# A Gelu mixture stage rebuilt: both sequences of a pair in one tile, the top-2 gate added in PSUM before Gelu

**Profile.** The page is one execution under the profiler, slowest core; times in us unless marked ns, Lnnn a source line. Parts: engine busy times, 40 slices in busy tenths (PEclk is TensorE's granted clock), DMA queues, the critical chain, the costliest instruction groups (busy, mean ns, idle before and its releaser), DMA issues. The chain is left out here.

```text
span 6787.0 us, 94591 instructions
## 1 busy us (share of the span) xinstructions
PE 5612.6 (83%) x30259; PEld 3940.1 (58%) x30259; DVE 3560.0 (52%) x5222; ACT 3199.1 (47%) x4844; POOL 2341.1 (34%) x1661
## 2 busy tenths in 40 slices
PE   2444464599999999999999999898644899979999
PEld 1122132477777777777777777688511333368888
DVE  3545522355555555555555555465543444467777
ACT  1332331366666666666666666444301344443443
POOL 6676500445445544554445444100032122200000
PEclk9676687799999999999999999999877899989999
DMA  1111122111111111111111111000001000010000
GB/s 36 33 35 27 31 73 98 56 53 46 47 49 50 50 48 48 45 54 45 49 49 47 52 47 36 29 19 28 18 28 62 29 19 19 19 36 9 19 19 12
DMA packets 201291, 265.99 MB, mean 39 GB/s; under 512 B 79840, under 2 KB 84320, under 8 KB 200448
## 3 DMA queue, kind: packets, MB, share of 16 engines
q1 hardware_dynamic: 182176, 243.94, 11.9%
q0 software_dynamic: 18688, 17.07, 1.3%
HBM read 203.15 MB, written 57.74 MB: 38 GB/s over the span
## 5 line engine op out<-in xcount | busy, mean ns | idle before, releaser
L1279 DVE TENSOR_REDUCE attn_nmax<-attn_logits 128x1 f32<-128x512 f32 x1024 | 705.5, 689 | 1284.0 <-PE attn_logits L1385 1279.3
L1385 PE MATMUL attn_logits<-attn_psi_high,attn_fq_high 128*128 128x512 f32 (+1 forms) x3072 | 1324.5, 431 | 64.5 <-POOL attn_psi_low L1100 56.0
L1100 POOL TENSOR_TENSOR attn_psi_low<-attn_psi,attn_psi_high 128x1536 fp32r<-128x1536 f32 x256 | 893.9, 3492 | 1231.5 <-ACT attn_psi_high L1177 1231.5
L1385 PE MATMUL attn_logits<-attn_psi_high,attn_fq_low 128*128 128x512 f32 (+1 forms) x3072 | 1213.1, 395 | 0.0
L1385 PE MATMUL attn_logits<-attn_psi_low,attn_fq_high 128*128 128x512 f32 (+1 forms) x3072 | 1212.0, 395 | 0.0
L1187 ACT ACTIVATE attn_prob<-attn_logits,attn_nmax 128x512 f32<-128x512 f32 x1024 | 701.1, 685 | 824.8 <-DVE attn_nmax L1279 823.3
L1385 PEld LDWEIGHTS attn_logits<-attn_psi_high,attn_fq_high 128*128 128x128 f32 (+1 forms) x3072 | 579.9, 189 | 327.3 <-issue 125.4
L1265 DVE SCALAR_TENSOR_TENSOR attn_psi<-attn_fk,attn_coef_c,attn_psi 128x512 f32<-128x512 f32 (+1 forms) x768 | 699.3, 938 | 101.8 <-POOL attn_fk L1080 52.3
L1385 PEld LDWEIGHTS attn_logits<-attn_psi_high,attn_fq_low 128*128 128x128 f32 (+1 forms) x3072 | 577.7, 188 | 133.8
L1385 PEld LDWEIGHTS attn_logits<-attn_psi_low,attn_fq_high 128*128 128x128 f32 (+1 forms) x3072 | 585.0, 190 | 106.2 <-issue 15.0
L1336 PE MATMUL attn_turning<-sb_params_attn,attn_prob 128*128 128x128 f32 x4096 | 617.1, 273 | 5.5 <-ACT attn_prob L1187 1.6
(11 more groups left out here) (393 smaller groups left out, 9001.5 us busy)
## 6 DMA issues: line engine op xcount, KB each, us to landing
attn_raw<-qk SPq DMA_DIRECT2D x128, 128.0 KB
attn_raw<-qk SPq DMA_DIRECT2D x128, 112.0 KB
tokens<-qkv_qkv SPq DMA_DIRECT2D x16, 768.0 KB, 3.4
attn_raw<-qk SPq DMA_DIRECT2D x128, 96.0 KB
attn_raw<-qk SPq DMA_DIRECT2D x128, 80.0 KB
token_emb<-hash_tables,token_idx POOLq DMA_INDIRECT x512, 2.4
qk<-qkv_qk SPq DMA_DIRECT2D x16, 512.0 KB
attn_raw<-qk SPq DMA_DIRECT2D x128, 64.0 KB
```

Source lines behind the costliest of these rows:

```text
L1100: nc.gpsimd.tensor_tensor(psi_lo[g % 2][:, :, :], psi[g % 2][:, :, :], psi_hi[g % 2][:, :, :].bitcast(F32), ALU.subtract).then_inc(psi_low ...
L1279: nc.vector.tensor_reduce(nmax[:, g % 2, t:t + 1], L[t][:, :], AX, ALU.max, negate=True).then_inc(maxes.sem, 1)
L1385: last = nc.tensor.matmul(L[t][:, :], a[n % 2][0:w, c, tt], b[g % 2][0:w, c, :], start=c == 0 and b is psi_hi and a is fq_high, stop=c == ...
```

**Starting point.**

| what | value |
|---|---|
| time, median of 3 runs | 6794.57 us (6783.82 to 6796.4) |
| profiled execution, its time | 6788.62 us |
| profiled execution, its span | 6787.0 us |
| first and last centering product of the Gelu stage (L1623), start | 4326.9, 4835.4 us |
| last sum with the residual (L1571), start | 4860.8 us |
| PE, DVE, ACT busy in 4600 to 4700 us | 92.75, 58.68, 48.48 us |
| PE clock granted in 4600 to 4700 us | 0.98 of full speed |
| PE, DVE, ACT busy over the span | 83%, 52%, 47% |

**Reference program.**

```python
def _L0_ffn_ref(x, Wg, bg, W1, b1, W2, b2):      # x: layernorm(h); E = 8, K = 2
    gate_scores = x @ Wg + bg
    _, idx = jax.lax.top_k(gate_scores, K)
    mask = jax.nn.one_hot(idx, E, dtype=x.dtype).sum(axis=-2)
    ...
    h = jax.nn.gelu(jnp.einsum('td,edh->teh', xf, W1) + b1[None], approximate=False)
    y = jnp.einsum('teh,ehd->ted', h, W2) + b2[None]
    out = jnp.einsum('ted,te->td', y, mf)
...
h = h + _L0_ffn_ref(_layernorm(h, axis=-1), L0_ffn_Wg, L0_ffn_bg, L0_ffn_W1, L0_ffn_b1, L0_ffn_W2, L0_ffn_b2)
```

**Patch.** The stage is written anew around single pairs. The up products are fp32, one for each sequence, on the two halves of the array's rows, and write into the two banks of one PSUM tile. Into the same banks a second product adds a far negative number (2^60 times -1) wherever the token did not choose the expert, so that Gelu gives zero there; Gelu takes both sequences, 1024 columns, at once. The down products have the weight as the stationary operand and all 512 tokens as the moving one, one half of the array's columns for each sequence, and add up over the eight experts in PSUM; the masking, the sum over experts and the final transposes on VectorE and TensorE are gone. A table of "missed" experts, turned on TensorE and copied once by VectorE, feeds the gate product and the bias product. Work is in two slots for each pair: four experts up of pair n-1, then the second four down of pair n-2; four experts up of pair n-1, then the first four down of the same pair. The norm, scores and ranks of pair n run between them. The class Count (a semaphore value i * per_round + per_round + j + 1) is in the kernel already.

In the diff the lines taken out of gelu_stage are left out, as they stand in the listing above.

```diff
--- before.py
+++ after.py
@@ -111,8 +111,8 @@
                  ("conv_b", P, HEADS), ("sel_b", 3 * HEADS, 3 * P), ("sel_c", 3 * HEADS, 3 * P),
                  ("sel_1", 3 * HEADS, P), ("last", P, 1), ("sel_r", P, P), ("wproj", P, 2 * D), ("bproj", P, 1),
                  ("eps", 3 * HEADS, 1)],
-        "gelu": [("cen2", P, P), ("avg2", P, P), ("ident", P, P), ("wg", P, 2 * NE), ("bg", P, NE),
-                 ("w1", P, NE * FH), ("b1", FH, NE), ("w2", FH, NE * P), ("b2", P, D), ("tri", P, NE * NE),
+        "gelu": [("cen2", P, P), ("avg2", P, P), ("ident", P, P), ("wg", P, 2 * NE), ("bg", P, NE), ("sel_mask", P, NE * P),
+                 ("w1", P, NE * FH), ("b1", FH, NE), ("w2", FH, NE * D), ("b2", P, 2 * D), ("tri", P, NE * NE),
                  ("eps", P, 1)],
         "ssm": [("cen2", P, P), ("avg2", P, P), ("lre", P, 1), ("lim", P, 1), ("lstep", P, 1), ("b_mine", P, D),
                 ("b_other", P, D), ("sgn", P, 1), ("c1", P, D), ("c2", P, D), ("neg1", P, 1), ("neg2", P, 1),
@@ -1436,254 +1436,273 @@
     nc.vector.tensor_scalar(mask[:, :, :], mask[:, :, :], 2.0, None, ALU.is_lt).then_inc(steps.mark("mask"), 1)
+def top2_missed(nc, done, step, score, ge, gt, rank, mask, tri):
+    a = score[:, :, :].rearrange("p n (e o) -> p n e o", o=1).to_broadcast((P, 2 * TB, NE, NE))
+    b = score[:, :, :].rearrange("p n (o e) -> p n o e", o=1).to_broadcast((P, 2 * TB, NE, NE))
+    def table(t):
+        return t.rearrange("p (o e f) -> p o e f", o=1, e=NE).to_broadcast((P, 2 * TB, NE, NE))
+    nc.vector.tensor_tensor(ge[:, :, :, :], b, a, ALU.is_ge)
+    nc.vector.tensor_tensor(gt[:, :, :, :], b, a, ALU.is_gt).then_inc(step, 1)
+    done(0)
+    nc.vector.tensor_tensor(ge[:, :, :, :], ge[:, :, :, :], table(tri), ALU.mult).then_inc(step, 1)
+    done(1)
+    nc.vector.tensor_tensor(ge[:, :, :, :], ge[:, :, :, :], gt[:, :, :, :], ALU.max).then_inc(step, 1)
+    done(2)
+    nc.vector.tensor_reduce(rank[:, :, :], ge[:, :, :, :], AX, ALU.add).then_inc(step, 1)
+    done(3)
+    nc.vector.tensor_scalar(mask, rank[:, :, :], 2.0, -1.0, ALU.is_lt, ALU.add).then_inc(step, 1)
+RANKS = 5
 def gelu_stage(nc, dram):
...
+    SLOT, QUAD = 2, NE // 2
+    TICKS, START = 2 * SLOT, 3 * SLOT
+    LOOPS = (PAIRS * SLOT - START) // TICKS
+    LAST = (PAIRS + 1) * SLOT + 1
+    FAR = float(2 ** 60)
     with ExitStack() as ctx:
...
+        def one(name, shape, dt=F32):
+            return ctx.enter_context(nc.sbuf_tensor(f"gelu_{name}", shape, dt))
+        def sb(name, shape, dt=F32, n=2):
+            return [one(f"{name}{k}", shape, dt) for k in range(n)]
         def sem(name):
             return nc.alloc_semaphore(f"gelu_{name}")
         params, par, params_loaded = load_params(nc, ctx, "gelu", dram)
...
+        x, xc, sq = one("x", [P, T]), one("xc", [P, T]), one("sq", [P, T])
+        xn = sb("xn", [P, T])
+        score, rank = one("score", [P, 2 * TB, NE]), one("rank", [P, 2 * TB, NE])
+        ge, gt = one("ge", [P, 2 * TB, NE, NE]), one("gt", [P, 2 * TB, NE, NE])
+        missed = one("missed", [P, 2 * TB, D])
+        sel = one("sel_far", [P, NE * P], F32R)
+        mt = sb("missed_turned", [P, T], F32R)
+        hid = sb("hid", [P, 2, T], n=NE)
+        resid, ho = one("resid", [P, T]), one("ho", [P, T])
+        U = [ctx.enter_context(nc.psum_tensor(f"gelu_up{k}", [P, 2, T], F32)) for k in range(2)]
+        O = [ctx.enter_context(nc.psum_tensor(f"gelu_out{k}", [P, T], F32)) for k in range(2)]
+        A = ctx.enter_context(nc.psum_tensor("gelu_spread", [P, T], F32))
+        R = ctx.enter_context(nc.psum_tensor("gelu_routed", [P, T], F32))
+        x_in, res_in, stored, ready, cleared = sem("x_in"), sem("residual_in"), sem("stored"), sem("select_ready"), sem("missed_cleared")
+        def count(name, per_pair):
+            return Count(sem(name), 2 * per_pair)
+        center_ps, centered, squared, var_ps = (count(n, 1) for n in ("center_ps", "centered", "squared", "var_ps"))
+        logged, rstd, xn_made, score_ps, scored = (count(n, 1) for n in ("logged", "rstd", "normed", "score_ps", "scored"))
+        ranked, missed_ps, missed_made = count("ranked", RANKS), count("missed_ps", 1), count("missed_turned", 1)
+        up, gelu, down, added = (count(n, k) for n, k in (("up", NE), ("gelu", NE), ("down", NE), ("added", 1)))
         block = ctx.enter_context(nc.Block())
...
+        def wait(eng, c, i, j):
+            eng.wait_ge(c.sem, c.value(i, j))
+        def prime(eng, *counts):
+            for c in counts:
+                eng.sem_inc(c.sem, c.per_round)
+        def there(base, pair):
+            return base is None or 0 <= 2 * base + pair < PAIRS
+        def run(eng, step):
+            for g in range(START):
+                step(0, g, 0)
+            with eng.Fori(0, LOOPS) as i:
+                for g in range(START, START + TICKS):
+                    step(i, g, None)
+            for g in range(START, LAST - TICKS * LOOPS):
+                step(LOOPS, g, LOOPS)
         @block.sync
         def _(sp):
             sp.dma_start(params[:, :], dram["params_gelu"]).then_inc(params_loaded, 16)
...
+            def step(i, g, base, pair):
+                n, r = divmod(g, SLOT)
+                if r == 0 and there(base, n + 1):
+                    wait(sp, center_ps, i, n)
+                    sp.dma_start(x[:, :], dram["h1"][bass.ds(pair(n + 1), 1), :, :].rearrange("a p t -> (a p) t")).then_inc(x_in, 16)
+                if r == 1 and there(base, n - 2):
+                    wait(sp, added, i, n - 2)
+                    sp.dma_start(dram["h2"][bass.ds(pair(n - 2), 1), :, :].rearrange("a p t -> (a p) t"), ho[:, :]).then_inc(stored, 16)
+                if r == 1 and there(base, n - 1):
+                    wait(sp, added, i, n - 2)
+                    sp.dma_start(resid[:, :], dram["h1"][bass.ds(pair(n - 1), 1), :, :].rearrange("a p t -> (a p) t")).then_inc(res_in, 16)
+            sp.dma_start(x[:, :], dram["h1"][0]).then_inc(x_in, 16)
+            for g in range(START):
+                step(0, g, 0, lambda n: n)
+            with sp.Fori(0, LOOPS) as i:
+                at_ = {n: sp.snap(i * 2 + n) for n in range(1, 6)}
+                for g in range(START, START + TICKS):
+                    step(i, g, None, lambda n: at_[n])
+            for g in range(START, LAST + 1 - TICKS * LOOPS):
+                step(LOOPS, g, LOOPS, lambda n: 2 * LOOPS + n)
+            sp.wait_ge(stored, 16 * PAIRS)
         @block.gpsimd
         def _(pool):
...
+            nc.gpsimd.memset(missed[:, :, :], 0.0).then_inc(cleared, 1)
+            pool.wait_ge(cleared, 1)
+            nc.gpsimd.memset(missed[:, :, NE:2 * NE], 1.0).then_inc(cleared, 1)
+        @block.scalar
+        def _(act):
+            prime(nc.scalar, centered, squared, logged, rstd, gelu)
+            act.wait_ge(params_loaded, 16)
+            nc.scalar.activation(sel[:, :], par("sel_mask"), ACT.Copy, scale=FAR).then_inc(ready, 1)
+            def center(i, n):
+                wait(act, center_ps, i, n)
+                wait(act, xn_made, i, n - 1)
+                nc.scalar.activation(xc[:, :], A[:, :], ACT.Copy).then_inc(centered.sem, 1)
+                nc.scalar.activation(sq[:, :], A[:, :], ACT.Square).then_inc(squared.sem, 1)
+            def root(i, n):
+                nc.scalar.preload_act_table_set("natural_log_exp_and_others")
+                wait(act, var_ps, i, n)
+                nc.scalar.activation(sq[:, :], A[:, :], ACT.Ln, bias=par("eps")).then_inc(logged.sem, 1)
+                wait(act, logged, i, n)
+                nc.scalar.activation(sq[:, :], sq[:, :], ACT.Exp, scale=-0.5).then_inc(rstd.sem, 1)
+            def gelus(i, p, e):
+                wait(act, up, i, p * NE + e)
+                wait(act, down, i, p * NE + e - NE)
+                nc.scalar.activation(hid[e][:, :, :], U[e % 2][:, :, :], ACT.Gelu, bias=par.cols("b1", e, e + 1)).then_inc(gelu.sem, 1)
+            def step(i, g, base):
+                n, r = divmod(g, SLOT)
+                if r == 0 and there(base, n):
+                    center(i, n)
+                if there(base, n - 1):
+                    for e in range(QUAD * r, QUAD * (r + 1)):
+                        gelus(i, n - 1, e)
+                if r == 0 and there(base, n):
+                    root(i, n)
+            run(act, step)
         @block.vector
         def _(dve):
...
+            prime(nc.vector, xn_made, scored, ranked, missed_made, added)
             dve.wait_ge(params_loaded, 16)
...
+            dve.wait_ge(cleared, 2)
+            def norm(i, n):
+                wait(dve, rstd, i, n)
+                wait(dve, centered, i, n)
+                wait(dve, up, i, (n - 2) * NE + NE - 1)
+                nc.vector.tensor_tensor(xn[n % 2][:, :], xc[:, :], sq[:, :], ALU.mult).then_inc(xn_made.sem, 1)
+            def ranks(i, n):
+                wait(dve, score_ps, i, n)
```

(152 more changed lines are left out.)

60 lines of the change are left out of this document (removed).

**Effect.** Change in run time: -2.4%.

The kernel after takes 6628.13 us (median of 4 runs, 6624.07 to 6637.6) against 6790.84 us (4 runs, 6783.82 to 6796.4) for the kernel before: a ratio of 0.9763, 95% interval 0.9746 to 0.978, or some 163 us less. The profiled execution took 6626.22 us, its span is 6624.6 us.

The account below looks back on a forecast made before the run. The stage was taken as bound by TensorE: 19.6 us of work plus 1.9 of waits a pair, 344 us for 16 pairs, plus 22, gives 366 against 537. Forecast 6625 us, 8 times in 10 between 6590 and 6690.

Parts of the forecast that it names:

- TensorE sets the pace of the stage: Gelu stage before the change: bound by TensorE, busy 92.75 of 100 us at clock 0.98; some 537 us, 33.5 a pair.
- neighbouring products on different halves run side by side at 0.86 us a couple: New up and down products: two fp32 products on different array halves overlap, about 0.86 us a couple with the tail hidden.
- The sum of TensorE's work per pair, 19.6 us: New Gelu stage: ups 6.9, gates 1.8, downs 6.9, bias 0.9, centre and variance 1.7, scores 0.9, transposes 0.5 us.
- The waits, 1.9 us per pair: New Gelu stage: 1.9 us added for third and fourth ups waiting for Gelu and for ranking steps nearly filling the downs.
- ScalarE is no longer far below TensorE: New Gelu stage, ScalarE per pair: Gelus 10.2, copy, square, Ln and Exp 2.5, table loads 2.6, together 15.3 us.
- The stage, 366 us, and the whole saving of 170: Gelu stage: 344 us for 16 pairs plus some 22 for the ends, 366 against 537; other stages keep their time.
- The way to end slower: Gelu stage: couples do not overlap, TensorE needs 37 us a pair, stage 600, kernel 6860 us; chance of slower 0.04.

**Why the prediction was right: the two halves of the array.**

**The main cause.** The 163 us come from TensorE working on both halves of its array at once. With the same rebuilt stage but its up and down products padded with zeros to the whole array, the kernel took 6865.74 us, slower than the kernel before (ratio 1.0103, 1.008 to 1.0125). Its Gelu stage took 617.3 us; with the products on halves the stage takes 380.3 us, and before the change it took 545.3. So the padding costs 237 us of the stage. Not all of that is the loss of the halves: some 38 us are an estimate of the price of changing between whole and half array around the gate products (0.30 us for the two changes per expert), and 2.7 us are the longer parameter load. Without these two the rebuilt stage on the whole array would still be some 30 us longer than the old one. The parts of the rest of the change (the order of work, the wide Gelu, the gate in PSUM) were not measured one by one. What it removed was seen in the old trace: eight waits of TensorE for VectorE's last sum, 39.7 us in all, and towards the end of each a stretch at the lower granted clock.

**That TensorE sets the pace of the stage: right.** It was busy 479.2 of the stage's 536 us before, at a mean granted clock of 0.96, and 345.9 of 370 us after, at 0.97. When only the order of the down products was changed, so that one sequence's four products come before the other's, the four experts' down products went from 3.6 to 5.35 us, which is 57 us for the 32 groups of them, and the stage grew by 54.7 us: nearly all of it showed.

**That neighbouring products on different halves run side by side at 0.86 us a couple: right.** A couple is one product of each sequence. The price was read from products of other stages (0.99 us for a row couple, 1.12 for a column couple). Four column couples now take 3.53 to 3.58 us, 0.88 to 0.90 each, and the same work on the whole array 6.97 us. The Trainium skill, page "TensorEngine Tiling (Array Packing)", section "Tiling Modes", says that different tiles can load weights and multiply in parallel; the 3.6 us agree.

**The sum of TensorE's work per pair, 19.6 us: a little low.** A pair of sequences takes 21.0 us of work. Up with gate is 1.19 us an expert and not 1.09, 0.8 us a pair; downs 7.1 for 6.9, centre and variance 2.0 for 1.7, scores 1.0 for 0.9. The sum had taken each product at the spacing of a long series; what comes on top where one kind of product follows another I had left out.

**The waits, 1.9 us per pair: right in size, wrong in part of the cause.** The loop body holds two pairs; they take 21.5 and 22.8 us, 22.1 on average, against 21.5 forecast; waiting is 0.4 and 1.7 us of it. I had counted waits for Gelu at the third and fourth of four experts' up products, and a delay by ranking. Gelu of 1024 columns takes 1.11 us and not the estimated 1.27, and with the gate product behind each up TensorE needs 1.19 us an expert, so that a plain Gelu hardly holds it (about 0.2 us for each four experts). Ranking is hidden altogether: the transposes of its result start as the last down pass ends. The large wait comes at one Gelu in 16: in one of the loop's two pairs its table load of 1.28 us stands behind the wait for the up product and is not done ahead of it, and TensorE idles 1.47 us. TensorE's work was taken 1.4 us too low per pair and the waits 0.8 us too high (1.1 us on average), so that the errors partly cancel.

**That ScalarE is no longer far below TensorE: right, and it caps the next gain.** It was busy 62.6 of 100 us, or 13.9 us a pair, where 15.3 were forecast. With the gate products left out, which are an estimated 42 us of TensorE's work, the stage shrank by only 11.3 us: the third of four up products then waits 0.35 us for a Gelu, and 1.71 us where the table comes late.

**The stage, 366 us, and the whole saving of 170: right as a saving, with two errors that offset each other.** The sum had 344 us for the 16 pairs and 22 for parameters, first norm and last downs. At the loop's mean of 22.1 us the pairs make 354. What is left for the ends is 22 us as forecast: 7.9 from the parameter load to the first centering product, and 14 more up to the last sum. That makes 377 us, 11 too few in the sum. But it was set against 537 us for the old stage, which were counted from the first centering product and so lacked the 7.5 us before it. Measured alike on both sides, from parameter load to parameter load, the saving is 165 us. Other stages kept their time within a few microseconds: 1922.3 us behind the stage before, 1921.5 after, and 3.3 us more ahead of it.

**The way to end slower: as a danger it did not come, and its price agrees in part by chance.** If the couples did not overlap, TensorE was to need 37 us a pair, the stage to take 600 us and the kernel 6860. With the up and down products on the whole array a pair took 36.6 to 36.9 us, the stage 617 and the kernel 6866. But the sum reaches 37 us only if the gate couples do not overlap either, and that run kept them on halves. It paid instead for the changes of form, which the forecast did not have. And 37 us a pair with 22 for the ends make 614, not 600.

**What to carry to other kernels.**

Where a product uses only half of the array's rows or columns, look for the other sequence's product to put on the other half, and read from a stage that already has the form whether the two overlap: passes of 0.595 us that fill only 0.227 us each are the sign. Issue the two alternately or in runs of at most four passes, and keep products of the whole array from alternating with those of halves. Once TensorE's work has shrunk, look at the engine behind it: here ScalarE's 1.11 us per expert stood just under TensorE's 1.19, and one late table load per loop turn was the largest wait.

**What the runs showed of the hardware.**

- A product can start on a free half of the array before products that come earlier in the program for the busy half: with eight passes of one half ahead of eight of the other, the other's first pass started 1.77 us in, with the fifth pass, while the sixth to eighth had not begun. With four passes of one half ahead it started 13 ns after the first, with three passes between them in the order (4509.219 and 4509.232 us), and a quad took 3.63 us. This showed on row halves as well: the second sequence's up product started 10 ns after the first's, with two passes between them in the order.
- Going from the whole array to halves and back cost TensorE about 0.3 us, an estimate from two runs: with the up products on the whole array and the gate products on halves an expert took 2.35 us where 1.72 and 0.23 us of passes stood; with both on halves it took 1.19 where 0.86 and 0.23 stood.
- Gelu costs less per column when it is wide: 734 ns for 512 columns before, 1114 ns for 1024 after.
- The same line of a loop body that holds two pairs had its table load ahead of the wait in one and behind it in the other; TensorE then idled 0.2 us in the one and 1.47 us in the other, and the pairs take 21.5 and 22.8 us.
- When TensorE stood idle for 5 us, the granted clock fell towards the end of that time and was 0.50 of full speed, its lower level, in the stretch that followed (4525.2 to 4531.8 us of the kernel before). Groups of two equal products started about 0.43 us apart there and 0.22 us apart once it was back at 1.00.
